# One attention and experts kernel: a later branch, the output of the second half of the tokens moved into the last unit, and more exponentials on VectorE

## The chip, the cores and the metric

The kernel runs on one core of one Trainium2 chip. The metric is the device time of one execution in microseconds; three executions were timed. Engines: TensorE (PE, and PEld for its weight loads), VectorE (DVE), ScalarE (ACT), GpSimd (POOL) and SyncE (SP), which issues most of the DMAs.

## The reference, cut to what matters

```python
x = L0_attn_x                                  # (16, 256, 128)
xn = _layernorm(x, axis=-1)
x = x + attn(xn) + ffn(xn)

# attn: 16 heads of 8, Q = xn Wq + bq, K = xn Wk + bk, V = xn Wv + bv
for cpm, iw in zip(cos(phase_modulators), interference_weights):    # 16 channels
    scores = einsum('bhqd,bhkd->bhqk', Q * cpm, K * cpm) * SCALE
    scores = scores * cos(KERR * scores * scores)
    acc += softmax(scores) @ V * iw
attn = (acc / 16) @ Wo + bo

# ffn: 8 experts, top 1, capacity 640 of 4096 tokens, 128 -> 512 relu -> 128
```

So the same scores of a head are scaled by 16 numbers, and for each of them the exponential of a 256x256 matrix is taken per batch and head: 16 x 16 x 16 x 256 x 256 = 268 million exponentials.

## The kernel before, in words

**Two paths.** A bound on the scores, from the norms of the columns of Wq and Wk and the biases, tells whether the cosine can be left out. `pre_vector`, `pre_scalar` and `pre_tensor` compute it into `flag`; `plain_or_general` (L1710) loads the flag on each engine and branches to the plain path or the general one. With these inputs the plain path runs.

**Units.** The 4096 tokens are two sides of 8 batches. A unit is one head on one side: 32 units, `u` 0 to 31, units 0 to 15 on side 0. A unit has 16 steps, `w` 0 to 15, one per channel. In each, ScalarE takes one exponential of the whole transposed score matrix `T[u % 2]` (128x4096) into a ring of two buffers `Pr` (`act_step`, L1298), and TensorE multiplies it with V (`pe_products`, L1169, 16 matmuls in two passes each, V with a column of ones). Channels are gathered in six groups; after each group VectorE copies the products out of the bank (`dve_products`, L1231), TensorE turns them (`pe_turn`, L1238), VectorE divides by the sums of the softmax (`dve_turned`, L1246 and L1250), and TensorE adds the channels in a bank (`pe_sum`, L1262). `dve_heads` (L1271) writes the unit's sum to `heads`.

**Chunks on VectorE.** The exponential of the last channel, `w` 15, is shared: VectorE makes `D_CHUNKS[u]` of its four chunks of 128x1024 with seven integer and float operations each (`dve_d_exp`, L1203 to L1221), spread over the steps by `D_OPS_AT`; ScalarE makes the rest in one shorter exponential (L1292), or none with four chunks. Now units 0 and 1 have none, unit 2 three, units 3 to 5 two, all later ones four.

**Side work.** While the exponentials run, the other engines make the scores of the next units (`pe_scores`, `pe_transposed`, with stacks of bf16 parts of Q and K that SP loads from DRAM, and rows of maxima by `load_rows`), the projections (`pe_part`, `dve_part`, `pool_part`, `sp_part` in unit 0), the second side's layer norm (unit 1) and its V, Q and K (units 2 to 5), the routing (unit 3), the experts (units 10 to 17), and in units 30 and 31 the output of side 0 (`pe_output`, `dve_output`). All of it is written out by hand in each engine's own program: a function `step(u, w, ...)` per engine, with tables (`COPY_AT`, `TURN_AT`, `SUM_AT`, `SPLIT_AFTER`) for the places. An engine runs its program in order; semaphores join the engines.

**Start.** `head_scalar`, `head_vector` and `head_tensor` stand behind the branch: they normalise side 0 (L530, L571), turn it (L435), project head 0 alone (L443), take its scores (L453) and maxima (L582), spread the maxima (L464), and make `T[0]` in two halves of four banks (L478, L481; copies at L566 and L601). `act_first_halves` then takes the first three exponentials in halves (L1309). The third goes to `shared`.

**End.** A second block (`fin`, L1857 to L1902) projects side 1: for each of four groups of tiles TensorE turns `heads` (L1873), ScalarE copies (L1886), TensorE multiplies by Wo (L1864), VectorE adds to `base` (L1893), SP stores (L1900).

Of the kernel before, what the change touches and what calls it, by code (L numbers as in the profile page):

```python
# [6 lines left out]
def attention_and_experts(nc, x, Wq, bq, Wk, bk, Wv, bv, Wo, bo, phase, weights, gate_w, w1, b1, w2, b2, out):  # L7
# [13 lines left out]
    HD = D // H  # L21
# [65 lines left out]
    with ctx:  # L87
# [126 lines left out]
        def scratch(n):  # L214
# [9 lines left out]
        norms, bias_abs, bound = scratch(2), scratch(2), scratch(4)  # L224
# [14 lines left out]
        w_squared, norms_made, norms_ready, bound_ready, bound_turned = (sem(n) for n in (  # L239
            "w_squared", "norms_made", "norms_ready", "bound_ready", "bound_turned"))  # L240
# [114 lines left out]
        def pre_scalar(act):  # L355
# [16 lines left out]
            nc.scalar.activation(ln[:, 1, 0:SIDE_TILES], ln[:, 0, 0:SIDE_TILES], ACT.Sqrt).then_inc(root_ready, 1)  # L372

        def pre_vector(dve):
# [36 lines left out]

            dve.wait_ge(bound_turned, 1)
            link(nc.vector.reduce_max(one[:, 0:1], banks[3][0:1, 0:P], AX.X))
            link(nc.vector.tensor_scalar(one[:, 1:2], one[:, 0:1], SCALE * HD, S_PLAIN, ALU.mult, ALU.is_lt))
            nc.vector.tensor_copy(flag[:, :], one[:, 1:2]).then_inc(flag_ready, 1)

        def pre_tensor(pe):
            pe.wait_ge(root_table, 1)
            pe.wait_ge(w_squared, 2)
            for i in range(2):  # L420
                ins = nc.tensor.matmul(banks[4][:, i:i + 1], wsq[:, i * D:(i + 1) * D], one_col[:, :], start=True, stop=True)
            ins.then_inc(norms_made, 1)
            pe.wait_ge(const_ready, 3)
            pe.wait_ge(bound_ready, 1)
            nc.tensor.transpose(banks[3][0:1, 0:P], bound[:, 2:3], ident[:, :]).then_inc(bound_turned, 1)

        def head_tensor(pe):
# [29 lines left out]

            def spread_max(half):
# [39 lines left out]
            pe.wait_ge(xT_copied, NQ_SIDE)
# [1426 lines left out]
```

## Time and profile before

| what | us |
|---|---|
| three timed executions | 1775.83, 1777.92, 1778.24 (median 1777.92) |
| the profiled execution, its own time | 1777.68 |
| its span in the trace | 1776.0 |
| ScalarE busy | 1717.8 (97%) |
| VectorE busy | 1506.6 (85%) |
| TensorE busy | 1488.9 (84%) |
| first exponential starts | 42.5 |
| last exponential ends | 1752.6 |
| TensorE's granted clock, mean | 0.992 |

The profiled execution's time lies 1.7 us above its span, so a position in the trace can be read as a position in the time. A share of busy time says which engine is full; where it stands idle, and for whom, is read from the timeline.

### The profile page before, as it was taken

To read this page: it belongs to the slowest core of one execution; us is meant where nothing else is said; L and a number is where in the kernel's file an instruction comes from. 1 tells how busy PE (TensorE), PEld (TensorE's weight loads), DVE (VectorE), ACT (ScalarE), POOL (GpSimd) and SP (SyncE) were. 2 spreads that over 40 slices of the span, in tenths; PEclk is the share of its full clock that TensorE was granted. 3 is DMA by queue.
4 is the path that set the end of the run, shared out by engine and by line. 5 is a ranking of instruction groups with operands and counts; after the bars stand their busy time and mean duration, and the time that the engine had idled before them with its cause. 6 is when DMAs were issued, how large, how long until landed. Compare 5 with 4: busy or idle time off the path is not lost. (4 is left out here: it accounts for less than half of the span.)

```text
span 1776.0 us, 45925 instructions
## 1 busy us (share of the span) xinstructions
PE 1488.9 (84%) x20120; PEld 955.6 (54%) x20120; DVE 1506.6 (85%) x2397; ACT 1717.8 (97%) x524; POOL 166.1 (9%) x184
## 2 busy tenths in 40 slices
PE   5978888887788899999999988878778778778877
PEld 4545555554455566666666655555445545445555
DVE  4555778888988999999999988899998888898784
ACT  3899999999999999999999999999999999999995
POOL 4404000111110000000000000123320000000000
PEclk8999999999999999999999999999999999999999
DMA  3200000110001111011110000000000000000001
GB/s 121 99 15 16 16 5 29 61 43 24 26 9 36 36 43 44 15 33 41 43 43 22 16 18 8 24 25 26 26 21 2 15 15 15 15 15 2 8 13 32
DMA packets 45566, 49.57 MB, mean 28 GB/s; under 512 B 7436, under 2 KB 38068, under 8 KB 45364
## 3 DMA queue, kind: packets, MB, share of 16 engines
q1 hardware_dynamic: 41920, 42.04, 7.4%
q0 software_dynamic: 2048, 4.20, 0.8%
q8 instruction: 164, 2.69, 0.6%
q10 hardware_dynamic: 1396, 0.33, 0.1%
q14 instruction: 38, 0.31, 0.1%
HBM read 30.44 MB, written 15.73 MB: 26 GB/s over the span
## 5 line engine op out<-in xcount | busy, mean ns | idle before, releaser
L1298 ACT ACTIVATE Pr<-T 128x4096 f32<-128x4096 f32 x479 | 1682.6, 3659 | 10.4 <-PE bank L1169 6.6
L1169 PE MATMUL bank<-Pr,Vst 128*32 128x256 f32 x15392 | 932.8, 382 | 257.8 <-ACT Pr L1298 141.3
L1169 PEld LDWEIGHTS bank<-Pr,Vst 128*32 128x32 f32 x15392 | 520.8, 109 | 553.0 <-issue 351.9
L1110 DVE COPY T<-bank 128x512 f32<-128x512 f32 x248 | 168.9, 684 | 73.0 <-PE bank L1104 71.3
L1094 DVE TENSOR_REDUCE negmax<-bank 128x2 f32<-128x512 f32 x248 | 158.6, 679 | 32.9 <-PE bank L1088 32.7
L1262 PE MATMUL bank_b<-terms,ident 128*128 128x128 f32 x1024 | 148.7, 278 | 0.4 <-DVE terms L1250 0.2
L1221 DVE SCALAR_TENSOR_TENSOR shared<-d_mantissa,shared 128x1024 f32<-128x1024 f32 x113 | 142.4, 1260 | 2.6
L1231 DVE TENSOR_SCALAR pv_s<-bank,row_scale 128x512 f32<-128x512 f32 x192 | 142.0, 740 | 0.8 <-PE bank L1169 0.8
L1218 DVE SCALAR_TENSOR_TENSOR shared<-shared,d_scaled 128x1024 f32<-128x1024 f32 x113 | 137.5, 1217 | 0.0
L1215 DVE SCALAR_TENSOR_TENSOR d_mantissa<-d_mantissa 128x1024 f32<-128x1024 f32 x113 | 137.3, 1215 | 0.0
L1262 PEld LDWEIGHTS bank_b<-terms,ident 128*128 128x128 f32 x1024 | 130.0, 191 | 13.5 <-issue 10.7
L1213 DVE SCALAR_TENSOR_TENSOR shared<-d_mantissa 128x1024 f32<-128x1024 f32 x113 | 137.0, 1212 | 0.0
L1203 DVE TENSOR_SCALAR d_scaled<-T,cd 128x1024 int32<-128x1024 f32 x113 | 89.2, 789 | 51.5 <-PE bank L1169 51.5
L1238 PE MATMUL bank<-ident,pv_s 128*128 128x128 f32 x768 | 117.1, 275 | 1.8 <-DVE pv_s L1231 1.8
L1314 POOL COPY Vst<-Vall 128x128 f32<-128x128 f32 x32 | 14.1, 440 | 1038.0 <-PE bank L1169 1023.8
L1246 DVE RECIPROCAL rsum<-bank 128x48 f32<-128x48 f32 (+1 forms) x192 | 79.5, 414 | 31.6 <-PE bank L1238 31.4
L1250 DVE TENSOR_TENSOR terms<-bank,rsum 128x384 f32<-128x384 f32 (+1 forms) x192 | 98.5, 513 | 6.6
L1238 PEld LDWEIGHTS bank<-ident,pv_s 128*128 128x128 f32 x768 | 90.0, 141 | 23.0 <-issue 13.2
L1104 PE MATMUL bank<-Qs,Ks 99*128 99x256 bf16 x496 | 95.9, 278 | 0.0
L1104 PEld LDWEIGHTS bank<-Qs,Ks 99*128 99x128 bf16 x496 | 28.9, 97 | 99.0 <-issue 98.8
L1206 DVE TENSOR_SCALAR d_mantissa<-d_scaled 128x1024 int32<-128x1024 int32 x113 | 77.6, 686 | 2.1
L1209 DVE TENSOR_SCALAR d_scaled<-d_scaled 128x1024 int32<-128x1024 int32 x113 | 77.1, 682 | 0.0
(229 smaller groups left out, 900.3 us busy)
## 6 DMA issues: line engine op xcount, KB each, us to landing
Ks<-qk_parts SPq DMA_DIRECT2D x30, 288.0 KB
Qs<-qk_parts SPq DMA_DIRECT2D x90, 96.0 KB
qk_parts<-work SPq DMA_DIRECT2D x12, 384.0 KB, 3.4
work<-in_L_ffn_w_dram SPq DMA_DIRECT2D x16, 256.0 KB, 3.6
dispatched<-d_scaled SPq DMA_DIRECT2D x5, 512.0 KB, 6.4
region<-dispatched SPq DMA_DIRECT2D x8, 320.0 KB, 3.4
expert_out<-work SPq DMA_DIRECT2D x8, 320.0 KB, 2.6
out_dram<-base SPq DMA_DIRECT2D x8, 256.0 KB, 2.2
```

Of the source, the lines that this page charges most:

```text
L1094: nc.vector.reduce_max(negmax[par][:, ds(p * QT, QT)], sc_bank[rr][:, :].rearrange("p (t k) -> p t k", k=SEQ), AX.X, negate=True).then_inc ...
L1104: ins = nc.tensor.matmul(sc_bank[rr][:, kt * SEQ:(kt + 1) * SEQ], Ks[par][0:STACK, ds(p * SEQ + kt * P, P)], Qs[par][0:STACK, ds(p * SEQ, ...
L1110: nc.vector.tensor_copy(T[par][:, ds(p * BANK, BANK)], sc_bank[rr][:, :]).then_inc(sc_read, 1)
L1169: ins = nc.tensor.matmul(bank[VC * j:VC * (j + 1), half * SEQ:(half + 1) * SEQ], Vst[par][:, at:at + VC], moving, start=opens and half == ...
L1213: ins = nc.vector.scalar_tensor_tensor(out_, d_mantissa[:, :], r1, d_mantissa[:, :], ALU.add, ALU.mult)
L1215: ins = nc.vector.scalar_tensor_tensor(d_mantissa[:, :], d_mantissa[:, :], r2, d_mantissa[:, :], ALU.add, ALU.mult)
L1218: ins = nc.vector.scalar_tensor_tensor(out_, out_, s1, d_scaled[:, :].bitcast(f32), ALU.add, ALU.mult)
L1221: ins = nc.vector.scalar_tensor_tensor(out_, d_mantissa[:, :], s2, out_, ALU.add, ALU.mult)
L1231: nc.vector.tensor_scalar(pv_s[q % 2][:, :], pv_bank[q % 2][:, :], row_scale[:, q:q + 1], None, ALU.mult).then_inc(pv_copied, 1)
L1238: ins = nc.tensor.transpose(tr_bank[:, i * P:(i + 1) * P], pv_s[q % 2][:, i * P:(i + 1) * P], ident[:, :])
L1262: ins = nc.tensor.matmul(sum_bank, ident[:, :], terms[n % 2][:, w - FIRST_OF[q], :], start=w == 0, stop=w == W - 1)
L1298: nc.scalar.activation(Pr[n % RING][:, :], T[par][:, :], ACT.Exp, scale=scales[u % 2][w]).then_inc(exp_done, 1)
```

## The change

Four things change.

1. **Branch late.** Layer norm's statistics come first on VectorE, and no square root is taken in the bound: it is compared by squares. What `head_*` did up to the first scores' maxima is moved into `pre_*`, ahead of the branch, with the squares, the bound and the flag between its pieces. ScalarE loads Sin's table between its second copy of `xnT` pieces and the second copy of Q. The maxima are spread behind the branch.
2. **Unit 0 in another order.** Partial projections (`pe_part`) go by `PARTS_AT`, scores of unit 1 at steps 6, 7, 9 and 10 (before 6 to 9), transposed scores 2, 3 and 3 at steps 12 to 14 (before 2 each at 12 to 15), the gate's logits in four pieces by `LOGITS0_AT`.
3. **Chunks.** `D_CHUNKS` is 3 in units 1 to 5.
4. **Output of side 1.** `OUT_AT` puts side 0's output wholly into unit 30 and that of side 1, without its last head (`OUT_ROWS` = 120 rows), into unit 31. The last exponential is taken in two halves. The last unit's sums are made turned (the operands of `pe_sum` are swapped), copied to `last_T`, and multiplied by `spread_rows`, a 128x2048 matrix with the last eight rows of Wo in each of its 16 blocks of the diagonal, which GpSimd clears and SP fills. The closing block is gone from the plain path; the general path keeps it as `general_output_*`.

```diff
@@ pre_scalar (behind it the moved normalise, copy_xT, copy_q) @@
-            act.wait_ge(norms_made, 1)
-            nc.scalar.activation(norms, banks[4][:, 0:2], ACT.Sqrt, scale=float(D)).then_inc(norms_ready, 1)
+            act.wait_ge(rstd_ready, 1)
+            normalise(0)
+            normalise(1)
+            copy_xT(0)
+            normalise(2)
+            normalise(3)
+            copy_xT(1)
+            act.wait_ge(first_in, 64)
+            copy_q(0)
+            copy_xT(2)
+            act.wait_ge(angle, 1)
+            nc.scalar.activation(ph[:, 2, :], ph[:, 1, :], ACT.Sin).then_inc(sine, 1)
+            copy_q(1)
+            copy_xT(3)
+            copy_q(2)
+            copy_q(3)
+            nc.scalar.activation(one_root, one_col[:, :], ACT.Exp)
@@ pre_vector, behind the scale and the normalised tiles @@
+            copy_k(0)
+            dve.wait_ge(norms_made, 1)
+            link(nc.vector.scalar_tensor_tensor(bound[:, 0:2], banks[4][:, 0:2], float(D), bias_sq, ALU.mult, ALU.add))
+            nc.vector.tensor_tensor(bound[:, 2:3], bound[:, 0:1], bound[:, 1:2], ALU.mult).then_inc(bound_ready, 1)
+            copy_k(1)
+            first_max(0)
+            first_max(1)
+            copy_k(2)
             dve.wait_ge(bound_turned, 1)
...
+            first_max(2)
+            first_max(3)
+            copy_k(3)
+            for b in range(HALF_B, SIDE_B):
+                first_max(b)
@@ head_tensor, behind the branch @@
+            pe.wait_ge(pool_const, 4)
             spread_max(0)
-            first_scores(3)
-            pe.wait_ge(pool_const, 4)
             first_transposed(0)
             pe.wait_ge(wv_in, 32)
             pe_v(pe, 0)
             spread_max(1)
-            pe_v(pe, 1)
             first_transposed(1)
-            pe_v(pe, 2)
-            pe_v(pe, 3)
+            for n in range(1, NQ_SIDE):
+                pe_v(pe, n)
@@ tables @@
-            D_CHUNKS = [{FIRST: 0, NORM: 0, SIDE: 3, ROUTE: 2, QKV: 2, PLAIN: 4, EXPERT: 4, FINAL: 4}[k] for k in KINDS]
+            D_CHUNKS = [{FIRST: 0, NORM: 3, SIDE: 3, ROUTE: 3, QKV: 3, PLAIN: 4, EXPERT: 4, FINAL: 4}[k] for k in KINDS]
+            LOGITS0_AT = {(0, 10): 0, (0, 13): 1, (0, 15): 2, (1, 0): 3}
+            PARTS_AT = {0: (0,), 1: (1,), 2: (2,), 3: (3,), 4: (4, 5), 5: (6, 7)}
+            OUT_AT = {(UNITS - 2, 1 + 4 * n + 2 * k): (n, 2 * k) for n in range(NQ_SIDE) for k in range(2)}
+            OUT_AT.update({(UNITS - 1, 5 + 2 * n + k): (NQ_SIDE + n, 2 * k) for n in range(NQ_SIDE) for k in range(2)})
@@ act_step @@
+                if (u, w) == LAST_EXP:
+                    for half, signal in enumerate((last_half, exp_done)):
+                        to, src = (t[:, :].rearrange("p (j h k) -> p j h k", j=GR, h=2)[:, :, half, :] for t in (Pr[n % RING], T[par]))
+                        nc.scalar.activation(to, src, ACT.Exp, scale=scales[u % 2][w]).then_inc(signal, 1)
+                    return
@@ end of plain_tensor @@
                 units(step)
+                pe_sum(pe, UNITS - 1, GROUPS - 3)
                 pe_turn(pe, UNITS - 1, GROUPS - 1)
                 pe_sum(pe, UNITS - 1, GROUPS - 2)
                 pe_sum(pe, UNITS - 1, GROUPS - 1)
+                pe.wait_ge(rows_spread, 16 * SIDE_TILES)
+                pe.wait_ge(x_read, XO + 4 * NQ_SIDE)
+                pe.wait_ge(sc_read, scores_read(UNITS - 1))
+                pe.wait_ge(summed, UNITS)
+                for n in range(NQ_SIDE):
+                    nc.tensor.matmul(last_banks[n][:, :], last_T, spread_rows[:, n * BANK:(n + 1) * BANK], start=True, stop=True).then_inc(o_last, 1)
@@ end of plain_vector @@
-                dve_heads(dve, UNITS - 1)
-                dve.wait_ge(summed, UNITS)
+                dve.wait_ge(terms_summed, UNITS * GROUPS)
+                nc.vector.tensor_copy(last_T, sum_bank).then_inc(summed, 1)
+                for n in range(NQ_SIDE):
+                    dve.wait_ge(o_last, n + 1)
+                    b = base[:, SIDE_TILES + n * TB:SIDE_TILES + (n + 1) * TB, :]
+                    nc.vector.tensor_tensor(b, b, last_banks[n][:, :].rearrange("p (t d) -> p t d", d=D), ALU.add).then_inc(o_final, 1)
@@ plain_gpsimd and plain_sync, at the start of unit 31 @@
+                pool.memset(spread_rows, 0.0).then_inc(spread_room, 1)
...
+                for j in range(GR):
+                    for q in range(BANK // P):
+                        row, t = (q * GR + j) * HD, q + GR * j
+                        sp.dma_start(spread_rows[row:row + HD, t * D:(t + 1) * D], Wo[D - HD:D, :]).then_inc(rows_spread, 16)
```

The order of TensorE's program in unit 0, from the third product (from `shared`) on: before, two partial projections (from `xnT` with `wq_s` and `wk_s`) stand behind each product.

```order
L1169 MATMUL bank<-shared,Vst 32x256 x16
L609 MATMUL bank<-xnT,wq_s 128x512
L609 MATMUL bank<-xnT,wk_s 128x512
L1169 MATMUL bank<-Pr,Vst 32x256 x32
L645 MATMUL bank<-ident,d_mantissa 128x32
L646 MATMUL bank<-ident,d_mantissa 128x8
L1238 MATMUL bank<-ident,pv_s 128x128 x4
L1169 MATMUL bank<-Pr,Vst 32x256 x16
L649 MATMUL bank<-gw_s,xnT 128x8 x16
```

And now:

```order
L1186 MATMUL bank<-shared,Vst 32x256 x16
L604 MATMUL bank<-xnT,wq_s 128x512
L1186 MATMUL bank<-Pr,Vst 32x256 x16
L604 MATMUL bank<-xnT,wk_s 128x512
L1186 MATMUL bank<-Pr,Vst 32x256 x16
L604 MATMUL bank<-xnT,wq_s 128x512
L604 MATMUL bank<-xnT,wk_s 128x512
L1255 MATMUL bank<-ident,pv_s 128x128 x4
L1186 MATMUL bank<-Pr,Vst 32x256 x16
L604 MATMUL bank<-xnT,wq_s 128x512
```

The fourth projection stands behind the product of step 3, where it stood ahead of the product of step 1, and the last one behind that of step 5.

VectorE's program in unit 1, from the last maxima split (step 3) to the copy of the rows of maxima (`nm_rows`, step 6), before:

```order
L1123 TENSOR_TENSOR nm_parts<-nm_rest,nm_parts 128x16
L1271 COPY xnT<-bank_b 128x4x4x8
L759 BN_STATS stats<-base 128x6 x8
L762 BN_AGGR mv<-stats 128x2 x8
L1246 RECIPROCAL rsum<-bank 128x48
L1250 TENSOR_TENSOR terms<-bank,rsum 128x384
L759 BN_STATS stats<-base 128x6 x8
L762 BN_AGGR mv<-stats 128x2 x8
L1137 COPY nm_rows<-bank_b 48x128
```

And now:

```order
L1136 TENSOR_TENSOR nm_parts<-nm_rest,nm_parts 128x16
L1291 COPY xnT<-bank_b 128x4x4x8
L1235 SCALAR_TENSOR_TENSOR shared<-shared,d_scaled 128x1024
L1238 SCALAR_TENSOR_TENSOR shared<-d_mantissa,shared 128x1024
L761 BN_STATS stats<-base 128x6 x8
L764 BN_AGGR mv<-stats 128x2 x8
L1263 RECIPROCAL rsum<-bank 128x48
L1267 TENSOR_TENSOR terms<-bank,rsum 128x384
L1220 TENSOR_SCALAR d_scaled<-T,cd 128x1024
L1223 TENSOR_SCALAR d_mantissa<-d_scaled 128x1024
L761 BN_STATS stats<-base 128x6 x8
L764 BN_AGGR mv<-stats 128x2 x8
```

Four operations of the chunks come between the split and the rows of maxima, two of them ahead of step 4's reciprocal.

TensorE's program from the chunk product of unit 31 (from `shared`) to its end, before:

```order
L1169 MATMUL bank<-shared,Vst 32x256 x16
L1262 MATMUL bank_b<-terms,ident 128x128 x3
L1169 MATMUL bank<-Pr,Vst 32x256 x16
L1238 MATMUL bank<-ident,pv_s 128x128 x8
L1262 MATMUL bank_b<-terms,ident 128x128 x5
```

And now:

```order
L1186 MATMUL bank<-shared,Vst 32x256 x16
L1255 MATMUL bank<-ident,pv_s 128x128 x4
L1186 MATMUL bank<-Pr,Vst 32x256 x16
L1282 MATMUL bank_b<-ident,terms 128x128 x3
L1255 MATMUL bank<-ident,pv_s 128x128 x4
L1282 MATMUL bank_b<-ident,terms 128x128 x5
L1468 MATMUL bank<-T,region 128x512 x4
```

The turn of group 4 has moved ahead of the last product and the sum of group 3 behind it, the sums' operands are swapped, and four matmuls of 512 columns stand at the end.

## Rows read from the trace of the kernel before

**Rows 1.** The page's costliest groups: busy, mean ns, idle before.

```profile
L1298 ACT ACTIVATE Pr<-T 128x4096 f32<-128x4096 f32 x479 | 1682.6, 3659 | 10.4 <-PE bank L1169 6.6 <-DVE T L1110 3.8
...
L1213 DVE SCALAR_TENSOR_TENSOR shared<-d_mantissa 128x1024 f32<-128x1024 f32 x113 | 137.0, 1212 | 0.0
...
L1206 DVE TENSOR_SCALAR d_mantissa<-d_scaled 128x1024 int32<-128x1024 int32 x113 | 77.6, 686 | 2.1
```

**Rows 2.** Timeline of ScalarE: start, length, what [idle before <-releaser].

```profile
42.54 3.71 ACT L1309 ACTIVATE Pr<-T 128x2048 f32<-128x2048 f32 x2 [0.71 <-issue]
...
47.96 3.70 ACT L1309 ACTIVATE Pr<-T 128x2048 f32<-128x2048 f32 x2
...
63.72 10.63 ACT L1298 ACTIVATE Pr<-T 128x4096 f32<-128x4096 f32 x3 [3.25 <-PE bank L1169]
...
107.91 109.09 ACT L1298 ACTIVATE Pr<-T 128x4096 f32<-128x4096 f32 x31 [3.76 <-DVE T L1110]
216.91 1.04 ACT L1292 ACTIVATE shared<-T 128x1024 f32<-128x1024 f32 x1
...
271.10 1.90 ACT L1292 ACTIVATE shared<-T 128x2048 f32<-128x2048 f32 x1
...
973.46 779.10 ACT L1298 ACTIVATE Pr<-T 128x4096 f32<-128x4096 f32 x222 [0.21 <-PE bank L1169]
```

**Rows 3.** The head: input loads (the view of tile base), then the timeline.

```profile
L261 SPq DMA_DIRECT2D base<-in_L_attn_x_dram x4: 452/512/945, 0.8 to 2.4; - x4
...
DMA to landing us min/median/max: 4.0/6.2/7.3
```

```profile
16.09 0.14 DVE L415 CAST flag<-shared 1x1 int32<-1x1 f32 x1
17.14 1.65 ACT L530 ACTIVATE region<-base,ln 128x128 f32<-128x128 f32 x4 [2.61 <-DVE flag L415]
...
29.85 2.08 PE L453 MATMUL bank<-T 8*128 8x256 f32 x8 [1.52 <-ACT T L540]
31.86 1.08 PE L464 MATMUL bank<-ident,negmax 128*32 128x128 f32 x16
```

**Rows 4.** Windows: PE, PEld, DVE, ACT, POOL busy, then TensorE's clock.

```profile
30.00:32.00 2.00, 2.00 (x12) 1.18 (x16) 0.04 (x1) 0.50 (x1) 1.91 (x4) 0.50 0.00 0
...
42.00:44.00 2.00, 2.00 (x21) 1.82 (x23) 0.66 (x1) 1.46 (x1) 0.00 (x0) 0.73 0.00 0
```

**Rows 5.** Timeline in unit 0: a pair of partial projections, and unit 1's first load.

```profile
52.24 1.12 PE L609 MATMUL bank<-xnT,wq_s 128*128 128x512 f32 x2
...
53.21 1.02 PE L609 MATMUL bank<-xnT,wk_s 128*128 128x512 f32 x2
...
61.60 0.91 SPq L182 DMA_DIRECT2D Ks<-qk_parts  x1
```

**Rows 6.** Windows: unit 1, most of unit 5, an expert's unit.

```profile
107.90:164.20 56.30, 42.60 (x577) 26.70 (x577) 30.34 (x90) 56.17 (x16) 16.36 (x18) 0.97 0.07 23
...
329.00:384.00 55.00, 49.06 (x644) 30.65 (x640) 45.65 (x74) 55.00 (x17) 9.24 (x10) 1.00 0.15 51
...
655.70:708.70 53.00, 51.11 (x664) 33.22 (x663) 51.16 (x84) 52.77 (x16) 0.30 (x1) 1.00 0.12 37
```

**Rows 7.** Timeline of the tail, from the last 18 exponentials on.

```profile
1689.10 63.46 ACT L1298 ACTIVATE Pr<-T 128x4096 f32<-128x4096 f32 x18
...
1753.64 1.93 PE L1169 MATMUL bank<-Pr,Vst 128*32 128x256 f32 x32
...
1760.28 0.29 DVE L1271 COPY xnT<-bank_b 128x128 f32<-128x128 f32 x1 [0.80 <-PE bank_b L1262]
1763.94 1.94 PE L1873 MATMUL bank<-ident,xnT 128*128 128x128 f32 x8 [3.70 <-PEq L1815]
...
1772.68 0.69 DVE L1893 TENSOR_TENSOR base<-base,bank 128x512 f32<-128x512 f32 x1 [0.27 <-PE bank L1864]
```

More of the change, by code:

```diff
@@ L410, in pre_vector, with copy_k @@
             nc.vector.scalar_tensor_tensor(ln[:, 3, s], mv[:, s, 0], -1.0, ln[:, 5, s], ALU.mult, ALU.mult).then_inc(rstd_ready, 1)
+            dve.wait_ge(rstd_ready, 1)
+            for t in range(0, SIDE_TILES, 2):
+                nc.vector.tensor_scalar(xn[:, t, :], base[:, t, :], mv[:, t, 0:1], ln[:, 5, t:t + 1],
+                                        ALU.subtract, ALU.mult).then_inc(xn_vector, 1)
+            def copy_k(n):
+                dve.wait_ge(qk_made, n + 1)
+                rows = slice(2 * RG * (n % 2), 2 * RG * (n % 2 + 1))
+                nc.vector.tensor_scalar(K0[rows, n * BANK:(n + 1) * BANK], banks[n % 2][2 * RG:4 * RG, :], b_first[2 * RG:4 * RG, :], None, ALU.add
+                                        ).then_inc(k_copied, 1)
@@ L415, in pre_vector @@
             nc.vector.tensor_copy(flag[:, :], one[:, 1:2]).then_inc(flag_ready, 1)
-        def pre_tensor(pe):
[L418 to L425, printed above, removed]
@@ L456, in first_scores, with head_tensor @@
                             ins.then_inc(first_made, 1)
+            pe.wait_ge(const_ready, 3)
+            turn_x(0)
+            turn_x(1)
+            pe.wait_ge(first_in, 64)
+            first_qk(0)
+            turn_x(2)
+            pe.wait_ge(w_squared, 2)
+            for i in range(2):
+                ins = nc.tensor.matmul(banks[4][:, i:i + 1], wsq[:, i * D:(i + 1) * D], one_col[:, :], start=True, stop=True)
+            ins.then_inc(norms_made, 1)
+            first_qk(1)
+            first_scores(0)
+            turn_x(3)
+            first_qk(2)
+            pe.wait_ge(bound_ready, 1)
+            first_scores(1)
+            pe.wait_ge(xT_copied, NQ_SIDE)
+            nc.tensor.transpose(banks[6][0:1, 0:P], bound[:, 2:3], ident[:, :]).then_inc(bound_turned, 1)
+            first_qk(3)
+            first_scores(2)
+            first_scores(3)
+        def head_tensor(pe):
             def spread_max(half):
@@ L1148, in pe_products @@
                 pe.wait_ge(v_staged, u + 1)
-                if not shares:
+                if not shares and (u, w) != LAST_EXP:
                     pe.wait_ge(exp_done, EXPS_BEFORE[u] + w + 1)
@@ L1261, in pe_sum @@
                 for w in range(FIRST_OF[q], LAST_OF[q] + 1):
-                    ins = nc.tensor.matmul(sum_bank, ident[:, :], terms[n % 2][:, w - FIRST_OF[q], :], start=w == 0, stop=w == W - 1)
+                    a, b = ident[:, :], terms[n % 2][:, w - FIRST_OF[q], :]
+                    if u == UNITS - 1:
+                        a, b = b, a
+                    ins = nc.tensor.matmul(sum_bank, a, b, start=w == 0, stop=w == W - 1)
                 ins.then_inc(terms_summed, 1)
@@ L1447, in step @@
                         dve_turn_max(dve, max_of(u), bank_b)
-                    if kind == FIRST and w < 3:
-                        dve_part(dve, 2 * w + 2)
-                        dve_part(dve, 2 * w + 3)
+                    if kind == FIRST:
+                        for m in PARTS_AT.get(w, ()):
+                            dve_part(dve, m)
                     for v, q in groups_at(COPY_AT, u, w):
@@ L1740, in all_general_tensor @@
                     pe_part(pe, m)
-                for i in (GB, LOGITS0):
-                    pe_gate(pe, i)
+                pe_gate(pe, GB)
+                for i in range(4):
+                    pe_logits0(pe, i)
                 for w in range(W):
```

295 lines of the change are left out of this document (128 added, 167 removed).

## The prediction

> **What bounds the kernel now.** I read the page's costliest groups first, then ScalarE's timeline, the head and the tail in the timeline of all engines, and last the windows by unit. ScalarE is the bound: its 479 exponentials of 128x4096 take 1682.6 of 1776.0 us, and it stood idle only 10.4 us before them [rows 1]. In the later units they run 222 in 779.10 us, 3.51 us apiece [rows 2]. So time can come back in four places only: the 42.5 us before the first exponential, the waits in units 0 and 1, the number and width of the exponentials, and the 23.5 us between the last one's end (1752.56) and the end of the span [rows 2, 7].
>
> **Exponentials.** Unit 1 goes from 16 long ones to 15 and one short one over one block column of four (128x1024); VectorE makes the other three. Units 3, 4 and 5 go from a short one of 128x2048 to one of 128x1024. The wide short one is 1.90 us busy, the narrow one 1.04 [rows 2]; two of the wide ones in a row take 3.71, so about 0.09 of each overlaps and the pitches are 1.81 and 0.95. Unit 1: -3.51 + 0.95 = -2.56. Units 3 to 5: 3 x -0.86 = -2.58. The very last long one is split in two halves: 2 x 1.81 for 3.51, +0.1. Sum **-5.0 us**, all of it on the bound engine (4.9 to 5.2).
>
> **Tail.** Now, after the last exponential, TensorE finishes the chunk product and one sum before the last product starts at 1753.64; VectorE's last copy of heads starts at 1760.28; the closing block starts its first matmul at 1763.94, after 3.70 us of idle that its own sequencer ended; four rounds of transpose, copy, projection and add end with an add at 1772.68 (0.69), and the final store lands 2.63 us after it [rows 7]. In the change the heads of units 16 to 30 are projected inside unit 31 (four more rounds at steps 5 to 12). After the last product only the last head is left: its sums come out already turned, one copy, four matmuls of 128x512 against a matrix with Wo's last eight rows on the diagonal, four adds. Going forward: the chunk product ends as now; one turn (four transposes; eight took 1.94 at half the clock [rows 7], so some 0.6) instead of a sum of six passes (some 0.8) lets the last product start 0.2 earlier, 1753.4. From the last product's start to the last copy's start is now 1760.28 - 1753.64 = 6.64, and the copy takes 0.29; the order of the pieces between is the same but for the sum before, so the copy ends near 1760.3. Moving the turn of group 4 ahead takes its turn, reciprocal and multiply out of that chain: group 5's copy out of the bank no longer waits behind them, worth about 1.4 us, so 1758.9. A matmul of this size starts 0.97 after the one before it and takes 1.0 to 1.1 [rows 5]: 4 x 0.97 = 3.9, then the add 0.69, then the same 2.63 to the end: 1758.9 + 3.9 + 0.9 + 2.6 = 1766.3, against 1776.0. I take off 0.3 for VectorE, which has four more copies and adds in unit 31. **-9.4 us.** If TensorE's clock is at half for the four matmuls, 4 us less (-5.4); with nothing late, -10. The SP queue's 16 loads of Wo rows and GpSimd's clearing of T[0] happen at the start of unit 31, some 50 us before their use; they are hidden by the whole unit, and the four stores of side 0 behind them on SP have until the end of it.
>
> **Head.** Now VectorE squares the weights before its statistics, and every engine waits for the flag, written at 16.2: ScalarE starts to normalise at 17.14 [rows 3]. In the change the statistics come first. The loads of the input take 4.0, 6.2 and 7.3 us to land (least, median, most), the last of side 0 is issued at 2.4 [rows 3], so it lands at 8.6 to 9.7; statistics of its four tiles, sums and root take some 3.8 more. No flag stands behind them, so normalising starts near 13.5, 3.7 us earlier. Most of this is then lost. The squares, the bound and the flag (about 2 us in all) now lie among VectorE's copies and maxima, and TensorE's branch lies between its last first-scores and the spread of the maxima. ScalarE took 0.9 us from the flag to its first work; I charge TensorE the same. By my count the spread starts at 30.0, now 31.86 [rows 3]. TensorE was granted 0.50 of its clock (1.2 of 2.4 GHz) from before 30 to 43 [rows 4], after a pause that ended at 29.85 [rows 3], and I expect the low level again, since the same thin matmuls surround the branch. The products for the second half of T[0] now come before the second round of V, but VectorE's program still has that round of V ahead of its copies of them. The eight passes of first scores at 29.85 ran two at a time and took 2.08 at the low level [rows 3]; those products are 32 passes, four at a time, so 4.2, or 2.1 at the high level; a round of V has as many columns as a projection, 1.0 at the high level [rows 5], 2.0 at the low. So the first exponential starts 2.8 us earlier, the upper halves find T[0] complete only at about 47 to 48, now 47.96 [rows 2]. **-1.0 us**; from +1 (clock low throughout) to -4.5 (it rises before the second products).
>
> **Unit 0.** From the upper halves (47.96) to unit 1's first exponential (107.91) now pass 59.95 us [rows 2]; without a wait it would be three halves and 13 long ones, 51.1. The waits are 3.25 and, out of the 6.6 of all units less eight of 0.2, 1.7 more for TensorE's products, and 3.76 for VectorE's copies into T [rows 1, 2]. In the change the eight partial projections go one after each product up to step 3, then two after each of steps 4 and 5, and TensorE starts the first product at once. A pair of projections takes 2.0 [rows 5], a product 1.93 [rows 7]. Step by step, product 3 ends at about 60.4, just when exponential 5 wants its buffer: the wait of 3.25 goes. But the fourth projection now ends near 61.4, not 54.2. From now's 54.2 to the issue of the first loads of unit 1's stack are 7.4 us (VectorE, GpSimd, store, landing) [rows 5], three more issues and a landing follow, some 5: the stack is there at about 73.7, while TensorE wants it at 71.7. Everything after slips by this: the second half load, the maxima, then the rows, which land near 96 where TensorE wants them at 94.3. I get waits of ScalarE of 0.8, 1.4, 1.3 and 0.4 and a last one for T of some 2.5: exponential 0 of unit 1 starts 57.8 after the upper halves instead of 59.95. **-2.2 us**; -0.5 if each landing is 1 us later, -8.6 if none is late.
>
> **VectorE in units 1 to 5.** A chunk is three operations of some 0.69 and four of 1.21 [rows 1], 7.0 us, 6.5 as they overlap. Unit 1 gets three chunks: 30.3 busy + 19.6 = 49.9 in a unit of 53.6 (15 x 3.51 + 0.95). Unit 5 gets one more: 45.7 + 6.5 = 52.2 in 53.6 [rows 6]. Units of an expert run at 51.2 in 53.0, and ScalarE is busy 52.77 of it, 0.2 lost [rows 6]. Counting the operations by step, VectorE is up to 3 us behind at step 4 and level at step 11. TensorE queues behind it for scores' banks, and ScalarE has one buffer of slack (1.6 us). **+1.0 us** for the four units; 0 to +6.
>
> **Sum.** 5.0 + 9.4 + 1.0 + 2.2 - 1.0 = 16.6 against the profiled execution's 1777.68 (span 1776.0 and 1.7 around it): 1761.1. That execution is 0.2 below the median of the runs shown, which changes nothing: **1761.0**.
>
> **A rule of the Trainium skill.** A row shows 0.9 us from flag over the branch [rows 3], another 3.70 us that the sequencer ended at the start of the closing block [rows 7]. The Trainium skill, Runtime: NRT & Kernel Launch, section Instruction fetch mechanics, says that a taken branch whose target isn't in the window already fetched must fetch it before the engine goes on. By this rule TensorE's branch, now on the path, would cost as much as the start of the closing block did, and the sum would be 1763.9; the 0.9 of ScalarE speaks against it.
>
> **Rivals.**
> - *Slow branch.* TensorE's branch takes 3.7 us like the start of the closing block: the head gives 2.8 less, 1763.8. For: it is taken with work queued on every engine. Against: ScalarE's 0.9 on the same branch. 0.10.
> - *No new wait.* The loads of unit 1 arrive in time and the clock rises early: head -4, unit 0 -8, 5.0, 9.4, stalls 0.5: 1752. For: landing times are known only to 1 us. 0.18.
> - *Cold tail.* The four last matmuls run at 0.50: 1765. For: in the head a pause of 1.5 us before 29.85 came with the fall [rows 3, 4]. Against: the new pauses are no longer than those that ScalarE's pace leaves anyway. 0.08.
> - *VectorE becomes the bound (slower).* Its idle time in units 3 to 5 stays as it is (55.0 - 45.7 = 9.3) [rows 6] and the chunk comes on top: 45.7 + 6.5 + 9.3 = 61.5 for 53.6, +7.9 in three units, and +5 in unit 1: 28.4 against gains of 17.6, 1788. It decides once the four units lose over 17.6 together, 4.4 each. For: 97% load with waits in a fixed order. Against: the units at 97% now lose 0.2. 0.04.
>
> **Chances and range.** My forecast, some waits left, 1757 to 1766, has 0.60. With 0.18 at 1752 and small misses of each term (unit 0 alone spans 8 us, VectorE's stalls 6), 8 in 10 lie in 1753.5 to 1768. The measurement can tell about 0.2%, 3.6 us: the tail alone brings over 5 even when cold, so faster is 0.93, within 0.2% 0.03, slower 0.04.
>
> **What would show it.** The profile after should have 478 long exponentials and a last store near 14 us after the last of them; the chunk form 128x1024 five times; normalising near 13.5; the upper halves near 47; TensorE waiting at unit 0's first scores and first transposed scores; a new wait of ScalarE for T of about 2.5 us before unit 1, below 1 us in units 1 to 5. I am wrong if ScalarE shows over 4 us of waits in units 1 to 5, if the clock is high between 30 and 43, or if the last exponential's end lies over 20 us before the span's.

## The result and the profile after

The changed kernel takes **1771.44 us** (median of 13 runs, 1767.11 to 1774.85) against 1777.5 for the kernel before beside it: ratio 0.9963, 95% interval 0.9955 to 0.9971. It is faster, by 6 us where 16.6 were forecast, and 1771.4 lies above the range. The profiled execution took 1770.11 (span 1768.4 against 1776.0), so the trace has to account for 7.6 us.

The page's groups for ScalarE [rows 1], and the view of its waits (us in total, times, longest):

```profile
L1323 ACT ACTIVATE Pr<-T 128x4096 f32<-128x4096 f32 x477 | 1676.2, 3603 | 15.1 <-PE bank L1186 12.4 <-DVE T L1123 2.7
L1312 ACT ACTIVATE shared<-T 128x1024 f32<-128x1024 f32 x5 | 5.2, 1041 | 0.0
```
```profile
ACT Pr L1323 <- PE bank L1186: 12.4, 14, 7.1
```

L1323 is the long exponential and L1312 the short one; "PE bank L1186" are TensorE's products, for whose end ScalarE waits when both its buffers are full. The exponentials are as the change says (477 long ones, one in halves, the narrow form five times), but the idle time ahead of the long ones rose from 10.4 to 15.1 us, and one wait alone is 7.1. ScalarE's timeline, from the head to unit 6 [rows 2]:

```profile
40.91 3.71 ACT L1334 ACTIVATE Pr<-T 128x2048 f32<-128x2048 f32 x2 [0.71 <-issue]
...
49.20 3.71 ACT L1334 ACTIVATE Pr<-T 128x2048 f32<-128x2048 f32 x2 [2.79 <-DVE T L596]
...
63.77 3.62 ACT L1323 ACTIVATE Pr<-T 128x4096 f32<-128x4096 f32 x1 [2.00 <-PE bank L1186]
...
106.80 52.75 ACT L1323 ACTIVATE Pr<-T 128x4096 f32<-128x4096 f32 x15 [2.67 <-DVE T L1123]
...
167.73 3.62 ACT L1323 ACTIVATE Pr<-T 128x4096 f32<-128x4096 f32 x1 [0.23 <-PE bank L1186]
178.44 42.22 ACT L1323 ACTIVATE Pr<-T 128x4096 f32<-128x4096 f32 x12 [7.09 <-PE bank L1186]
...
275.71 52.73 ACT L1323 ACTIVATE Pr<-T 128x4096 f32<-128x4096 f32 x15
...
382.85 7.11 ACT L1323 ACTIVATE Pr<-T 128x4096 f32<-128x4096 f32 x2
```

By stage, in us, after against before:

| stage | after | before | difference |
|---|---|---|---|
| head: start of the upper halves | 49.20 | 47.96 | +1.24 |
| unit 0: from there to unit 1's first exponential | 57.60 | 59.95 | -2.35 |
| units 1 to 5 (to 382.85; before 107.91 to 381.73) | 276.05 | 273.82 | +2.23 |
| units 6 to 31 | | | +0.33 |
| tail: end of the last exponential to end of span | 14.39 | 23.44 | -9.05 |
| sum | | | -7.6 |

The tail, in the timelines of ScalarE, TensorE and VectorE [rows 7]:

```profile
1750.32 3.69 ACT L1321 ACTIVATE Pr<-T 128x2048 f32<-128x2048 f32 x2
```
```profile
1760.30 3.67 PE L1468 MATMUL bank<-T,region 128*128 128x512 f32 x8 [0.47 <-DVE region L1531]
```
```profile
1759.87 0.29 DVE L1531 COPY region<-bank_b 128x128 f32<-128x128 f32 x1 [0.80 <-PE bank_b L1282]
...
1764.01 0.69 DVE L1535 TENSOR_TENSOR base<-base,bank 128x512 f32<-128x512 f32 x1 [0.17 <-PE bank L1468]
```

No branch stands between the last copy and the four matmuls (0.47 us of idle), and the last add ends 10.7 us after the last exponential.

**The 7.09 us wait.** It stands in unit 2, where the kernel before had none. "The split" below is four small VectorE operations (L1130 to L1136) that cut the row maxima of a later unit, 16 columns, into bf16 parts; TensorE then turns these parts (L1143). Read backwards from the wait: TensorE's timeline, then VectorE's, then GpSimd's.

```profile
168.04 0.60 PE L728 MATMUL bank<-ident,region 128*128 128x128 f32 x4
174.63 0.27 PE L1143 MATMUL bank<-identb,nm_parts 128*128 128x128 bf16 x1 [5.98 <-issue]
174.82 3.54 PE L1186 MATMUL bank<-Pr,Vst 128*32 128x256 f32 x32
```
```profile
165.18 1.29 DVE L1107 TENSOR_REDUCE negmax<-bank 128x2 f32<-128x512 f32 x2 [1.57 <-PE bank L1101]
...
167.34 0.26 DVE L1130 CAST nm_parts<-negmax 128x16 bf16<-128x16 f32 x1
167.64 2.28 DVE L1132 TENSOR_TENSOR nm_rest<-negmax,nm_parts 128x16 f32<-128x16 f32 x1
169.96 2.27 DVE L1134 CAST nm_parts<-nm_rest 128x16 bf16<-128x16 f32 x1
172.26 2.26 DVE L1136 TENSOR_TENSOR nm_parts<-nm_rest,nm_parts 128x16 bf16<-128x16 f32 x1
```
```profile
147.68 17.42 POOL L709 TENSOR_SCALAR region<-base,mv,ln 128x128 f32<-128x128 f32 x16 [38.72 <-DVE ln L775]
165.18 9.31 POOL L717 TENSOR_TENSOR base<-base,bo_s 128x1024 f32<-128x1024 f32 x4
```

The timeline says "issue" for TensorE's 5.98, as if nothing held it; but its turn of the maxima reads what L1136 writes, and starts 0.1 us after that ends. It stands ahead of unit 2's products in TensorE's program, and ScalarE has no free buffer until a product is done. VectorE's three operations of 16 columns take 2.27 each, just the length of one of GpSimd's four additions (9.31 / 4 = 2.33). In the kernel before, these were GpSimd's rows and the first two operations of VectorE's split:

```profile
147.75 12.48 POOL L707 TENSOR_SCALAR region<-base,mv,ln 128x128 f32<-128x128 f32 x16 [41.15 <-DVE ln L773]
160.31 9.39 POOL L715 TENSOR_TENSOR base<-base,bo_s 128x1024 f32<-128x1024 f32 x4
```
```profile
168.98 0.77 DVE L1117 CAST nm_parts<-negmax 128x16 bf16<-128x16 f32 x1
...
169.78 0.20 DVE L1119 TENSOR_TENSOR nm_rest<-negmax,nm_parts 128x16 f32<-128x16 f32 x1
```

There the additions ended at 169.70 and touched only the first operation of the split (0.77 us, the others 0.2). Now the same 16 normalisations, with VectorE's chunk operations beside them, take 17.42 instead of 12.48 (experiments 5 and 6 show that the chunks do this), and the additions slide onto the split. The windows show what the pause costs on top (columns as in rows 4):

```profile
168.00:170.00 2.00, 0.65 (x6) 0.41 (x4) 1.97 (x2) 2.00 (x1) 2.00 (x2) 1.00 0.00 0
...
172.00:174.00 2.00, 0.00 (x0) 0.00 (x0) 1.97 (x2) 0.00 (x0) 2.00 (x2) 0.50 0.00 0
```

During the idle time TensorE's granted clock falls from 1.00 to 0.50 (2.4 to 1.2 GHz), and the next product takes 3.54 us instead of 1.93.

### The profile page after: what moved, and what is told of

Its sections match the earlier page's. It is cut to its first block, busy times and chain, and to the rows that moved or that the text cites. A ratio compares the mean times of both kernels' runs of the same rounds, so it can differ in the third digit from the quotient of the medians.

```text
span 1768.4 us, 45997 instructions
## 1 busy us (share of the span) xinstructions
PE 1491.2 (84%) x20128; PEld 950.7 (54%) x20128; DVE 1558.5 (88%) x2447; ACT 1711.1 (97%) x520; POOL 173.3 (10%) x185
## 4 chain that ended last, share of the span: by engine, by line
ACT 77%; PE 17%; issue 3%; DVE 1%; DMA 1%; SPq 0%; POOL 0%; DVEq 0%
ACT Pr L1323 77%; PE bank L1186 10%; PE bank L960 2%; PE bank_b L1282 1%; PE bank L1255 1%; PE bank L1117 0%; DMA base<-in_L_attn_x_dram 0%; PE bank L604 0%; PE bank L1101 0%; PE bank L548 0%; PE bank L574 0%; PE bank L499 0%; PE bank L489 0%; PE bank L953 0%; PE bank L1468 0%
## 5 line engine op out<-in xcount | busy, mean ns | idle before, releaser
L1323 ACT ACTIVATE Pr<-T 128x4096 f32<-128x4096 f32 x477 | 1676.2, 3603 | 15.1 <-PE bank L1186 12.4
L1186 PE MATMUL bank<-Pr,Vst 128*32 128x256 f32 x15360 | 931.3, 382 | 240.8 <-ACT Pr L1323 129.2
L1186 PEld LDWEIGHTS bank<-Pr,Vst 128*32 128x32 f32 x15360 | 515.7, 109 | 538.0 <-issue 333.8
L1238 DVE SCALAR_TENSOR_TENSOR shared<-d_mantissa,shared 128x1024 f32<-128x1024 f32 x119 | 150.0, 1261 | 2.8
L1235 DVE SCALAR_TENSOR_TENSOR shared<-shared,d_scaled 128x1024 f32<-128x1024 f32 x119 | 145.1, 1219 | 0.1
L1232 DVE SCALAR_TENSOR_TENSOR d_mantissa<-d_mantissa 128x1024 f32<-128x1024 f32 x119 | 144.8, 1217 | 0.0
L1230 DVE SCALAR_TENSOR_TENSOR shared<-d_mantissa 128x1024 f32<-128x1024 f32 x119 | 144.7, 1216 | 0.1
L1282 PE MATMUL bank_b<-terms,ident 128*128 128x128 f32 x992 | 143.7, 277 | 0.3 <-DVE terms L1267 0.3
L1220 DVE TENSOR_SCALAR d_scaled<-T,cd 128x1024 int32<-128x1024 f32 x119 | 94.1, 790 | 50.0 <-PE bank L1186 50.0
L1223 DVE TENSOR_SCALAR d_mantissa<-d_scaled 128x1024 int32<-128x1024 int32 x119 | 81.9, 689 | 2.3
L1226 DVE TENSOR_SCALAR d_scaled<-d_scaled 128x1024 int32<-128x1024 int32 x119 | 81.5, 685 | 0.0
```

What stands on the lines that cost most here:

```text
L1186: ins = nc.tensor.matmul(bank[VC * j:VC * (j + 1), half * SEQ:(half + 1) * SEQ], Vst[par][:, at:at + VC], moving, start=opens and half == ...
L1230: ins = nc.vector.scalar_tensor_tensor(out_, d_mantissa[:, :], r1, d_mantissa[:, :], ALU.add, ALU.mult)
L1232: ins = nc.vector.scalar_tensor_tensor(d_mantissa[:, :], d_mantissa[:, :], r2, d_mantissa[:, :], ALU.add, ALU.mult)
L1235: ins = nc.vector.scalar_tensor_tensor(out_, out_, s1, d_scaled[:, :].bitcast(f32), ALU.add, ALU.mult)
L1238: ins = nc.vector.scalar_tensor_tensor(out_, d_mantissa[:, :], s2, out_, ALU.add, ALU.mult)
L1282: ins = nc.tensor.matmul(sum_bank, a, b, start=w == 0, stop=w == W - 1)
```

## The experiments

Each of the ten kernels was timed 5 to 12 times beside the kernel before, whose medians there were 1777.1 to 1777.8. Ratios are to that kernel, with a 95% interval behind them; a difference from the changed kernel is one of medians.

**1. Additions later** (the changed kernel):

```
                     if u == 1:
                         pool_side1(pool)
-                        pool_output_bias(pool)
                     unit(u)
                     stage_next(pool, u)
+                    if u == 1:
+                        pool.wait_ge(exp_done, EXPS_BEFORE[2] + 8)
+                        pool_output_bias(pool)
```

> The changed kernel, with GpSimd's four additions of the output bias (4 x 2.3 us, in the changed kernel from 165.18 to 174.42) held back until eight exponentials of unit 2 are done, some 30 us later. Theory A (VectorE's three 16-element operations of the split at 167.64, 2.27 us each, stand still for one GpSimd addition each, TensorE's turn of the maxima waits for them ahead of its products, and ScalarE for those): each of the three takes about 0.2 us again, ScalarE's 7.09 us wait in unit 2 is gone, units 1 to 5 take 269 us instead of 276.05, and the time is 1764.4 (1763 to 1767; more where the additions hold up VectorE's divisions in the second half of unit 2). Theory B (the wait comes from VectorE's own new chunk operations in unit 1, which make the split late): the 7 us stay, 1771.4.

Measured: 1765.0 (ratio 0.9925, 0.9912 to 0.9938), 6.4 below the changed kernel. VectorE's timeline at the split, and ScalarE's through unit 2:

```profile
167.58 0.16 DVE L1130 CAST nm_parts<-negmax 128x16 bf16<-128x16 f32 x1
167.78 0.18 DVE L1132 TENSOR_TENSOR nm_rest<-negmax,nm_parts 128x16 f32<-128x16 f32 x1
```
```profile
167.97 45.72 ACT L1323 ACTIVATE Pr<-T 128x4096 f32<-128x4096 f32 x13 [0.23 <-PE bank L1186]
```

The normalising still takes 17.42, the split starts when it did, and the wait is gone: units 1 to 5 take 268.8 us (107.04 to 375.86) for 276.05. B is out as the cause of this wait. The additions now take 11.80 us for 9.31 and VectorE's chunk operations beside them up to 3.40 for 1.21, but ScalarE shows no wait over 0.23 us in units 1 to 5: there VectorE has slack.

**2. The same additions in 16 pieces**, same place:

```
-                for c in range(CHUNKS):
-                    b = base[:, c * CH:(c + 1) * CH, :]
...
+                for c in range(4 * CHUNKS):
+                    b = base[:, c * CH // 4:(c + 1) * CH // 4, :]
```

> The changed kernel, with the same additions at the same place in 16 instructions of 256 elements instead of 4 of 1024. If VectorE is instead slowed by GpSimd's traffic as such, whatever the length of its instructions: the three still take 2.2 us each, 1771.4. Theory B: 1771.4 too, with the split's operations short.

Measured: 1766.78 (0.9938, 0.9925 to 0.9951). VectorE's timeline:

```profile
164.75 0.67 DVE L1130 CAST nm_parts<-negmax 128x16 bf16<-128x16 f32 x1
165.46 0.65 DVE L1132 TENSOR_TENSOR nm_rest<-negmax,nm_parts 128x16 f32<-128x16 f32 x1
166.15 0.65 DVE L1134 CAST nm_parts<-nm_rest 128x16 bf16<-128x16 f32 x1
```

A quarter of the instruction's length, 0.65 for 2.27. ScalarE still waits three times in unit 2, 0.81 to 0.99 us each, and units 1 to 5 take 272.0 us, so 4.1 of experiment 1's 7.2 come back, though the additions take longer (13.39 us). So a small operation waits for the end of the one GpSimd instruction under way, then gets through ahead of the next. The four operations read on-chip memory; the maxima, which read a bank of TensorE's results, took 1.29 a pair beside the additions (at 165.18, above) as elsewhere.

**3. The collision forced on the kernel before:**

```
                 pool.wait_ge(xn1_ready, SIDE_TILES)
+                pool.wait_ge(sc_read, 5 * SIDE_B + 1)
                 for c in range(CHUNKS):
```

> The kernel before, with GpSimd's four additions held back until VectorE has read all but one of unit 3's maxima, so that they start just ahead of VectorE's split for unit 3 (they ran from 160.31 to 169.65, the split from 168.98). Nothing of VectorE's load changes. Theory A: three or four operations of the split take 2.2 us each, the split ends some 7 us later, ScalarE waits 5 to 8 us in unit 2 step 3, and the time rises from 1777.5 to about 1784 (1781 to 1786). Theory B: no such wait, 1777.5.

Measured: 1784.58 (1.0037, 1.0025 to 1.0049), +6.8. Its VectorE and ScalarE:

```profile
170.12 2.29 DVE L1120 TENSOR_TENSOR nm_rest<-negmax,nm_parts 128x16 f32<-128x16 f32 x1
172.44 2.28 DVE L1122 CAST nm_parts<-nm_rest 128x16 bf16<-128x16 f32 x1
```
```profile
181.03 3.62 ACT L1299 ACTIVATE Pr<-T 128x4096 f32<-128x4096 f32 x1 [6.12 <-PE bank L1170]
```

Here the additions start at 167.67, for 160.31 before. With no chunk in unit 1 at all, the place of 9.3 us of GpSimd work alone makes the wait.

**4. VectorE's order in the head** (the changed kernel):

```
             dve_v(dve, 0)
-            dve_v(dve, 1)
             for b in range(HALF_B):
                 dve.wait_ge(t0_made, HALF_B + b + 1)
...
+            dve_v(dve, 1)
             dve_v(dve, 2)
```

> The changed kernel, with VectorE's copies of the first scores' upper half (four of 0.6 to 0.7 us from 46.69) put ahead of its copy of the second block of values (46.09), for which it waited 6.56 us while the upper half lay ready from about 44.0. Theory (the 2.79 us that ScalarE waits at 49.20 are this order in VectorE's program): the copies end near 46.6, the upper halves start at 46.5 instead of 49.20, time 1768.7 (1768 to 1770). Rival (what follows in unit 0, the projections and the parts for unit 1, is late as well and takes the 2.7 us back as longer waits in unit 0): the upper halves start at 46.5 but unit 1 still starts at 106.8, 1771.4.

Measured: 1767.18 (0.994, 0.9927 to 0.9953), 4.3 below the changed kernel. ScalarE:

```profile
38.89 3.71 ACT L1334 ACTIVATE Pr<-T 128x2048 f32<-128x2048 f32 x2 [0.71 <-issue]
...
44.56 3.71 ACT L1334 ACTIVATE Pr<-T 128x2048 f32<-128x2048 f32 x2 [0.16 <-DVE T L595]
```

C holds: the wait is 0.16 for 2.79, and unit 0 gives nothing of it back (56.96 us from here to unit 1's first exponential, 57.60 in the changed kernel). The time is 0.8 below the range that was expected. In the profiled executions, 4.4 apart, this edit gives 2.6 and unit 0 0.6; the start of the first exponential, which the edit can't move, gives 2.0 more (38.89 here, 40.91 in the changed kernel), and units 6 to 31 and the tail take 1.0 back. That start differs between profiles of one and the same head: 40.79 in experiment 1, 38.92 in 2. So 3.2 us is the better estimate of what the edit gives.

**5. The chunk table alone, on the kernel before; 6. the changed kernel without it:**

```
-            D_CHUNKS = [{FIRST: 0, NORM: 0, SIDE: 3, ROUTE: 2, QKV: 2, ...
+            D_CHUNKS = [{FIRST: 0, NORM: 3, SIDE: 3, ROUTE: 3, QKV: 3, ...
```

> The kernel before with nothing but the changed table of VectorE's chunks (three in each of units 1 to 5). Theory A (VectorE's chunk operations in unit 1 stretch GpSimd's normalising from 12.5 to 17.4 us, which moves its four additions onto the split for unit 3): the exponentials give back 5.1 us, the wait of some 7 us stands in unit 2 here too, time 1779.5 (1778 to 1781), so slower than before by 2. Rival (the wait needs the changed head or unit 0, which move unit 1 against GpSimd's work): no such wait, 1772.4.

> The changed kernel with the table of VectorE's chunks as before (none in unit 1, three in unit 2, two in units 3 to 5). Theory A: the exponentials cost 5.1 us more, the 7.1 us wait is gone, time 1769.4 (1768 to 1771), faster than the changed kernel by 2. Rival as above: the wait stays, 1776.5.

Measured: 1780.54 (1.0021, 1.0010 to 1.0031) for the table alone, 1766.37 (0.9942, 0.9924 to 0.9961) without it. ScalarE and GpSimd in 5, then GpSimd in 6, where ScalarE shows no long wait in unit 2:

```profile
179.65 42.21 ACT L1298 ACTIVATE Pr<-T 128x4096 f32<-128x4096 f32 x12 [7.13 <-PE bank L1169]
```
```profile
148.84 17.42 POOL L707 TENSOR_SCALAR region<-base,mv,ln 128x128 f32<-128x128 f32 x16 [42.33 <-DVE ln L773]
```
```profile
144.01 12.48 POOL L709 TENSOR_SCALAR region<-base,mv,ln 128x128 f32<-128x128 f32 x16 [37.46 <-DVE ln L775]
```
The one piece of the change that was to bring 5 us of exponentials makes either kernel slower: units 1 to 5 take 276.2 us in 5 for 273.8 in the kernel before, and 273.6 in 6 for 276.1 in the changed one, 2.4 us in both. Experiment 6 lies 3.0 below the 1769.4 expected and 1.6 outside its range; 2.2 of that is again the head (upper halves at 46.97, 49.20 in the changed kernel's trace).

**7. The tail alone, on the kernel before** (all edits of the last side, the last unit and the end; none of head, unit 0 or chunks):

> The kernel before with the tail of the changed one alone (three blocks of the last side projected in the last unit, the last head by the block-diagonal, the last exponential in halves, no closing block). If the terms of the sum stand by themselves: the span ends 14.4 us after the last exponential instead of 23.4, time 1777.5 - 9.0 = 1768.5 (1767.5 to 1769.5). Rival (the tail is short only with the changed head or a warm clock from elsewhere): 1770 or more.

Measured: 1770.54 (0.9958, 0.9945 to 0.9972). By the ratio that is -7.5 with -9.8 to -5.0 as its interval, by medians -6.5; it lies 1 us above the range expected, on the side that had been given to the rival. The rival itself, a tail that is short only beside the other parts, is out: in the profile the span ends 14.8 us after the last exponential, which is 8.6 less than before. That execution was the slowest of six (1774.12), and in it unit 1 started at 112.62 instead of 107.91, with the same head as before. The trace shows two places: VectorE's statistics start 1.2 us later, at 10.88, and TensorE's products for the upper half run at a granted clock of 0.50 (the window 44 to 46; 1.00 in the kernel before). For the other five executions, 1769.5 to 1773.3, there is no trace, and why their median falls 2 us short of the tail's 8.6 stays open.

**9. Head and unit 0 alone, on the kernel before:**

> The kernel before with the changed head and the changed order of unit 0 alone (chunks and tail as before). If the terms stand by themselves: the exponentials of the upper halves start at 49.2 or, where the clock falls later, at 47.0 (47.96 before), unit 0 takes 57.6 us instead of 59.95, no wait of 7 us in unit 2, time 1777.5 + 1.2 - 2.35 = 1776.4, or 1774.2 with the later clock. As the prediction had it (head -1.0, unit 0 -2.2): 1774.3. Rival (the head moves unit 1 against GpSimd's additions and brings the long wait by itself): 1781 or more.

Measured: 1775.15 (0.9981, 0.9971 to 0.9992), -2.6 by medians, between the two values given. No long wait in unit 2. ScalarE:

```profile
42.37 3.71 ACT L1310 ACTIVATE Pr<-T 128x2048 f32<-128x2048 f32 x2 [0.70 <-issue]
...
50.68 3.71 ACT L1310 ACTIVATE Pr<-T 128x2048 f32<-128x2048 f32 x2 [2.80 <-DVE T L596]
```

The three parts nearly add up by medians: chunks +3.5, tail -6.5, head and unit 0 -2.6, together -5.6; the whole change -6.1.

**8. Both cures** (edits 1 and 4 together):

> The changed kernel with both cures: GpSimd's additions held back to the second half of unit 2, and VectorE's copies of the upper half ahead of the second block of values. If the two waits are independent, their gains add: 1771.4 - 6.4 - 3 (to -4.2, what that edit alone measured) = 1761.5 (1760 to 1763), faster than both kernels. Rival (the head's gain only moves unit 1 against GpSimd's stream and comes back as another wait): 1764 or more.

Measured: **1762.39** (1760.93 to 1762.93; 0.9910, 0.9895 to 0.9924), faster than both kernels, by 9.0 us than the changed one. ScalarE:

```profile
165.05 45.72 ACT L1323 ACTIVATE Pr<-T 128x4096 f32<-128x4096 f32 x13 [0.21 <-PE bank L1186]
```

Upper halves start at 46.81, and behind the first exponential of unit 1 no wait over 0.21 us until unit 6.

**10. Both cures, and a fourth chunk in unit 1** (`NORM: 4`):

> The version with both cures, and VectorE computing all four chunks of unit 1 instead of three, so that ScalarE's 1.04 us exponential there falls away. If unit 1 has room on VectorE: 1762.4 - 1.0 = 1761.4. Rival (VectorE's seven more operations stretch GpSimd's normalising beyond 17.4 us, or come late for the products of unit 2, and ScalarE waits): 1763 or more.

Measured: 1772.25 (0.9969, 0.9957 to 0.9980), 10 us worse for one exponential of 1 us less. ScalarE, VectorE and TensorE:

```profile
172.11 3.63 ACT L1323 ACTIVATE Pr<-T 128x4096 f32<-128x4096 f32 x1 [8.32 <-PE bank L1186]
```
```profile
164.63 1.21 DVE L1235 SCALAR_TENSOR_TENSOR shared<-shared,d_scaled 128x1024 f32<-128x1024 f32 x1
165.77 1.27 DVE L1107 TENSOR_REDUCE negmax<-bank 128x2 f32<-128x512 f32 x2
```
```profile
166.59 1.18 PE L1101 MATMUL bank<-Ks,Qs 72*128 72x256 bf16 x4 [3.61 <-DVE negmax L1107]
```

Here B is true, for the wait of 8.32: the split's operations take 0.17 each, but start at 170.25 instead of 164.66 (experiment 8), behind chunk operations without a gap, and TensorE waits up to 3.61 us for maxima. The rival "VectorE becomes the bound" has its point in unit 1 between three chunks and four. GpSimd's normalising grew again, to 20.87. A second wait of 3.95 us stands at 212.49, behind a product that took 3.64 us and GpSimd's additions (194.59 to 206.40); no experiment separates these.

## Why the prediction went wrong

- **Exponentials, -5.0:** measured -5.1 (276.05 less 7.3 of new waits, against 273.82). Right.
- **Tail, -9.4:** -9.05. The last copy ends 6.15 us after the last exponential (6.3 forecast), the four matmuls stand 0.86 apart (0.97), TensorE was not cold (granted clock 1.00); but the span ends 3.7 us after the last add, where 2.63 was carried over from before.
- **Head, -1.0:** +1.24 in the profiled execution, and this term missed too. Normalising starts at 14.41 (13.5), the spread at 30.54 (30.0), with no idle time for TensorE's branch (its last first-scores end at 30.6): the slow branch is out. The Trainium skill, Runtime: NRT & Kernel Launch, section Instruction fetch mechanics, has a taken branch whose target isn't in the window already fetched wait for the fetch; no wait of that kind shows on TensorE here. The products for the upper half ended at 44.0, but VectorE's copies of them began at 46.69, behind the second block of values, for which it waited:

```profile
46.09 0.69 DVE L199 TENSOR_TENSOR Vall<-bank,bv_s 128x512 f32<-128x512 f32 x1 [6.56 <-PE bank L574]
46.69 1.28 DVE L596 COPY T<-bank 128x512 f32<-128x512 f32 x2
```

  I had named this order, a round of V ahead of the copies, and my two times for the head imply a wait of some 1.8 us by it (first exponential at 39.7, three halves of 5.4 in all, upper halves at 47.0); it was 2.79. The other 1.2 us of the miss is the first exponential, at 40.91. Experiments 4 and 8 remove the wait.
- **Unit 0, -2.2:** -2.35 (57.60 against 57.8 forecast), though by other waits: 2.00, 0.16, 1.00 and the last for T 2.67. The sum came out right, the waits by step didn't, so part of the agreement is luck.
- **VectorE in units 1 to 5, +1.0 (0 to +6):** this is the step that failed. Forecast were +1.0, at most +6; the new waits came to +7.3, 7.09 of them one wait. I had counted VectorE against its own time and TensorE behind it, and for units 3 to 5 that holds: their third chunk cost no wait. What I left out was the third party. In the kernel before, GpSimd works from 147.7 to 169.7 on the memory that VectorE's chunk operations also use, and its work ends just where VectorE does four tiny operations on which TensorE and ScalarE hang. The window of unit 1 (VectorE 30.3 busy, room for 19.6; GpSimd 16.4) doesn't show where GpSimd's work lies; GpSimd's timeline, and the 0.77 us of the split's first operation, would have.

In us of the profiled executions, 9.0 were missing: 6.3 from that step, 2.2 from the head, 0.3 each from the tail and units 6 to 31, less 0.2 that unit 0 and the exponentials gave beyond their forecasts. The rival "VectorE becomes the bound" has a slip in its sum (3 x 7.9 + 5 is 28.7, not 28.4), which changes no chance.

"Over 4 us of waits in units 1 to 5" was one of the three marks of being wrong that I had set, and the only one that was met.

A rule stands beside this. The Trainium skill, SBUF — State Buffer, section Who interferes with whom, says that a VectorE instruction with two inputs from that memory contends with a GpSimd instruction that reads it, and one in a two-port mode, as a copy, cast or tensor_scalar can be, with GpSimd too; that the first one holds the shared ports for its whole instruction, and that on this chip a reduction (tensor_reduce) never contends. Experiments 1 to 3 agree in each point they reach: 2.27 and 0.65 us follow the length of GpSimd's instruction, and the maxima keep their 1.29.

## What to carry to other kernels

Before giving an engine more work, look at what the engine that it excludes from the on-chip memory (GpSimd here) does in that stretch, not only at busy shares. Here 20 us more of VectorE's work, for which VectorE had room, pushed 9.3 us of GpSimd's work 5 us later, onto four tiny operations for which TensorE and so the bound engine waited. Tiny dependent operations paid one whole instruction of the other engine each (2.27 us for 0.2), so long instructions without a due time belong where no such chain stands (here 24 us later, -6.4 us), or in short pieces (-4.7 by medians, 4.1 in the traces' units 1 to 5). And when products are moved earlier in one engine's program, move their consumer in the other engine's too.

## What the runs showed that I had not expected

- The exclusion works both ways, and who pays differs: 16 GpSimd instructions went from 12.48 to 17.42 and 20.87 us while VectorE's long chunk operations beside them stayed at 1.21 (the shorter L1223 and L1226 took 0.82 for 0.69); against four long ones, VectorE's went to 3.40.
- A stall on VectorE is paid twice: TensorE, idle for 5.98 us, came back at clock 0.50 and took 1.6 us more for its first product.
- The same head starts its upper halves between 46.97 and 50.68 in the profiles of five kernels that share it (the changed one and experiments 1, 2, 6 and 9), so a term of 1 us in the head can't be read from one trace. The time between first and upper halves, 8.3 us with the old order and 5.67 with the new, doesn't vary. What varies lies ahead, in TensorE's speed. A pass of the last first scores in the changed kernel, and in experiment 2:

```profile
29.09 0.63 PE L499 MATMUL bank<-T 8*128 8x256 f32 x1
```
```profile
27.93 0.37 PE L499 MATMUL bank<-T 8*128 8x256 f32 x1
```

  In the three profiles whose first exponential starts at 38.7 to 38.9 (experiments 2, 4 and 6) these passes take 0.37 us, and the group of transposes that starts at 19 to 20 us 0.60 to 0.69; in the five where it starts at 40.8 to 42.4 (the changed kernel, 1, 8, 9 and 10) 0.63 and 1.06. The granted clock of 28 to 30 us is 0.76 to 0.87 in the first, 0.50 to 0.59 in four of the others; in 9, where the passes start at 30.02, it is 0.50 from 30 to 32. So in the early ones the fall to half clock comes behind these passes, in the late ones ahead of them; what moves that fall stays open.
